# Two fronts of an attention kernel: another engine for the root, another way to turn queries and keys, and new instruction lists

**Trace summary.** One profiled execution on the slowest core, in us unless ns is written; L12 is line 12 of the kernel. 1 busy time (PEld: TensorE's weight loads), 2 busy tenths in 40 slices (PEclk: granted clock), 3 DMA queues, 4 the chain that ended last, 5 costly groups with the idle time before them and its releaser, 6 DMA issues.

```text
span 490.0 us, 16203 instructions
## 1 busy us (share of the span) xinstructions
PE 434.9 (89%) x6323; PEld 247.6 (51%) x6323; DVE 342.8 (70%) x944; ACT 335.8 (69%) x442; POOL 198.9 (41%) x482
## 2 busy tenths in 40 slices
PE   0417688899999999999998999999999999999998
PEld 0204244444654546457444464466554457667775
DVE  1799998775175764968787269728764757978866
ACT  0125489989789899976989957998889784051010
POOL 4567657787058751620438021512212501612101
PEclk9999599999999999999999999999999999999999
DMA  7531152022103420020003200100000200110000
GB/s 193 146 44 44 43 82 62 1 57 59 22 3 44 45 46 3 3 51 7 3 13 44 46 3 7 44 11 1 8 7 2 46 12 3 33 25 1 11 1 13
DMA packets 47530, 15.81 MB, mean 32 GB/s; under 512 B 40536, under 2 KB 46816, under 8 KB 47456
## 3 DMA queue, kind: packets, MB, share of 16 engines
q1 hardware_dynamic: 44032, 12.10, 13.0%
q10 hardware_dynamic: 3424, 2.68, 1.9%
HBM read 4.15 MB, written 1.05 MB: 11 GB/s over the span
## 4 chain that ended last, share of the span: by engine, by line
PE 52%; DVE 17%; POOL 11%; issue 8%; ACT 8%; DMA 2%; SPq 1%; ACTq 0%; DVEq 0%; POOLq 0%
PE psum L1140 17%; ACT prob L978 8%; PE psum L1111 7%; PE psum L1120 6%; PE psum L1247 5%; PE psum L1236 5%; PE psum L1105 3%; DVE qe_g L1470 2%; PE psum L1206 2%; DVE early L1376 1%; PE psum L1153 1%; DVE early L1372 1%; PE psum L1171 1%; DVE qe_g L1467 1%; PE psum L1224 1%
## 5 line engine op out<-in xcount | busy, mean ns | idle before, releaser
L978 ACT ACTIVATE prob<-psum 128x1024 f32<-128x1024 f32 (+3 forms) x352 | 300.5, 941 | 67.6 <-PE psum L1111 67.0
L1140 PE MATMUL psum<-prob,V 128*32 128x256 f32 (+3 forms) x3040 | 167.6, 350 | 10.0 <-POOL prob L912 5.0
L1140 PEld LDWEIGHTS psum<-prob,V 128*32 128x32 f32 x3040 | 81.6, 110 | 63.1 <-issue 33.9
L1111 PE MATMUL psum<-qT,kT 32*128 32x256 f16 (+3 forms) x1520 | 91.8, 255 | 23.0 <-DMA qT<-qe_g 11.0
L1111 PEld LDWEIGHTS psum<-qT,kT 32*128 32x128 f16 x1520 | 33.2, 92 | 90.0 <-issue 75.3
L912 POOL TENSOR_SCALAR_AFFINE_SELECT prob<-prob 128x512 f32<-128x512 f32 x64 | 43.2, 693 | 38.9 <-ACT prob L978 38.3
L1120 PE MATMUL psum<-band,identb 128*128 128x320 bf16 x279 | 39.8, 299 | 0.0
L930 POOL TENSOR_SCALAR frs<-fmv 128x1 f32<-128x1 f32 x16 | 3.2, 201 | 77.4 <-DVE fmv L1615 77.2
L1120 PEld LDWEIGHTS psum<-band,identb 128*128 128x128 bf16 x279 | 26.9, 98 | 10.3 <-DVE X L1489 0.2
L1247 PE MATMUL psum<-t2T,h1p 128*128 128x512 f16 x128 | 30.3, 380 | 0.0
L1236 PE MATMUL psum<-early,t1T 128*128 128x256 f16 x256 | 30.1, 273 | 0.0
(11 more groups left out here) (213 smaller groups left out, 632.1 us busy)
## 6 DMA issues: line engine op xcount, KB each, us to landing
X<-in_L_attn_hidden_dram SPq DMA_DIRECT2D x8, 128.0 KB, 5.8
early<-in_L_ffn_expert_w_dram ACTq DMA_DIRECT2D x1, 1024.0 KB, 7.0
out_dram<-X SPq DMA_DIRECT2D x16, 64.0 KB, 1.5
rope<-in_rope_dram SPq DMA_DIRECT2D x1, 256.0 KB, 3.6
early<-in_L_ffn_shared_w_dram ACTq DMA_DIRECT2D x2, 128.0 KB, 9.3
qT<-qe_l SPq DMA_TRANSPOSE x16, 2.4
kT<-ke_g SPq DMA_TRANSPOSE x8, 3.0
qT<-qe_g SPq DMA_TRANSPOSE x8, 2.7
```

Source lines behind the costliest of these rows:

```text
L978: act.activation(d, src, ACT.Exp, scale=float(HD) ** -0.5 * QSCALE ** -2).then_inc(exp_done, 1)
L1111: ins = pe.matmul(psum[:, at[m] + c:at[m] + c + w], kT[a][rows, t % kept[a], g, :], query_rows(a, b, g, rows, q, w), start=(a == G and k = ...
L1140: ins = pe.matmul(o[32 * m:32 * m + 32, at + q:at + q + w], V[a][:, t % kept[a], V_AT[g]:V_AT[g] + 32], prob[:, n % NP, m, c:c + w], start ...
```

**Timings so far.**

| what | value |
|---|---|
| time, median of 3 runs | 493.1 us (492.89 to 494.01) |
| profiled execution, its own time | 491.7 us |
| its span | 490.0 us |
| PE busy | 434.9 us (89%), with the fill matmuls |
| DVE busy | 342.8 us (70%) |
| ACT busy | 335.8 us (69%) |
| POOL busy | 198.9 us (41%) |
| PE busy from 100 to 200, 200 to 300 and 300 to 400 us | 96.08, 95.17 and 96.24 us |

**Computes.**

```python
def qk_norm(x):
    return x * jax.lax.rsqrt(jnp.mean(x * x, axis=-1, keepdims=True) + EPS)
...
q, k = (rope(q, BASE_L), rope(k, BASE_L))
q, k = (qk_norm(q), qk_norm(k))
k, v = (repeat_kv(k), repeat_kv(v))
...
mask = (diff >= 0) & (diff < WIN)
return merge_heads(sdpa(q, k, v, mask)) @ wo
```

**Change tried.** Two of the sixteen fronts, that of the first global block and that of the last local one (`TURNED`), are done otherwise. Their root is computed on VectorE in eleven chained steps; TensorE turns their queries and keys by matmuls with the identity, and ScalarE copies them out of PSUM. The other fourteen fronts stay as they were. In the product of queries and keys TensorE waits for them once for each block, not once for each unit, and in the product with V the wait for the projection comes once for each block. KNOBS and all of PULL have new values, and the lists of all engines are drawn anew from them.

```diff
-KNOBS = {"half1": 2530, "half0": 4064, "whole": 0.09, "look": 0.02, "merge": 0.81, "stay": 779}
+KNOBS = {"half1": 1813, "half0": 6192, "whole": 0.26, "look": 0.01, "merge": 0.64, "stay": 5}
...
 BLOCKS = [(0, 2), (2, 2), (4, 2), (6, 2), (8, 2), (10, 2), (12, 2), (14, 2)]
 NB = len(BLOCKS)
+TURNED = ((G, 0), (L, NB - 1))
 NP = 4
 SCORE_PAIRS = 3
 PE, DVE, POOL, ACT_E, SP = range(5)
 HOP = (0.22, 0.1, 0.08, 0.2, 2.6)
 CLOCK_WINDOW, CLOCK_DROP, CLOCK_RISE = 3.41, 0.49, 0.85
+NEWTON = (4.7, 4.2)
...
-        op((DVE, "proj", a, b), (2.7, 1.6), (PE, "proj", a, b), (POOL, "weights"), *old(DVE, "split", a, p), *old(POOL, "ksplit", a, p),
+        split_before = [(DVE, "split", a, p), (POOL, "ksplit", a, p)] if b else []
+        op((DVE, "proj", a, b), (2.7, 1.6), (PE, "proj", a, b), (POOL, "weights"), *split_before,
            *([(PE, "pv", L, o, KVH - 1, 0)] if o >= 0 and not g else []))
-        op((POOL, "proj", a, b), (4.7, 4.2), (DVE, "proj", a, b), *old(DVE, "split", a, p), *old(POOL, "ksplit", a, p))
-        op((POOL, "ksplit", a, b), (2.47, 1.35), (POOL, "proj", a, b), *old(SP, "kT", a, p))
-        op((DVE, "split", a, b), (2.95, 1.6), (POOL, "proj", a, b), *old(SP, "qT", a, p))
-        op((SP, "kT", a, b), 1.2, (POOL, "ksplit", a, b), *([("Q", L, o, KVH - 1, 0)] if o >= 0 and not g else []))
+        keys_read = [] if not b else [(PE, "kturn", a, p)] if (a, p) in TURNED else [(SP, "kT", a, p)]
+        queries_read = [] if not b else [(PE, "qturn", a, p)] if (a, p) in TURNED else [(SP, "qT", a, p)]
+        keys_old = [("Q", L, o, KVH - 1, 0)] if o >= 0 and not g else []
         o = b - Q_KEPT[a]
-        op((SP, "qT", a, b), 1.2 if g or count(b) == 1 else 2.4, (DVE, "split", a, b),
-           *([("Q", a, o, *units_of(a, o)[-1])] if o >= 0 else []))
+        queries_old = [("Q", a, o, *units_of(a, o)[-1])] if o >= 0 else []
+        if (a, b) in TURNED:
+            op((DVE, "root", a, b), (2.25, 2.1), (DVE, "proj", a, b))
+            op((POOL, "ksplit", a, b), (2.6, 1.4), (DVE, "root", a, b), *keys_read)
+            op((DVE, "split", a, b), (2.6, 1.5), (DVE, "root", a, b), *queries_read)
+            for name, half, old_use in (("kturn", (POOL, "ksplit", a, b), keys_old), ("qturn", (DVE, "split", a, b), queries_old)):
+                op((PE, name, a, b), (0.47, 0.24), half,
+                   bank=[((ACT_E, name, a, b), -0.47 * (count(b) - 1 - i)) for i in range(count(b))])
+                op((ACT_E, name, a, b), (0.94, 0.47), (PE, name, a, b), *old_use)
+            return
+        op((POOL, "proj", a, b), NEWTON, (DVE, "proj", a, b), *split_before)
+        op((POOL, "ksplit", a, b), (2.47, 1.35), (POOL, "proj", a, b), *keys_read)
+        op((DVE, "split", a, b), (2.95, 1.6), (POOL, "proj", a, b), *queries_read)
+        op((SP, "kT", a, b), 1.2, (POOL, "ksplit", a, b), *keys_old)
+        op((SP, "qT", a, b), 1.2 if g or count(b) == 1 else 2.4, (DVE, "split", a, b), *queries_old)
...
+        def keys_free(eng, a, b):
+
+            if (a, b) in TURNED:
+                wait_full(eng, ("kturn", a, b), count(b) - 1)
+            elif keys_turned(a, b):
+                eng.wait_ge(kT_in[a], keys_turned(a, b))
+
+        def queries_free(eng, a, b):
+
+            if (a, b) in TURNED:
+                wait_full(eng, ("qturn", a, b), count(b) - 1)
+            elif turned(a, b):
+                eng.wait_ge(qT_in[a], turned(a, b))
+
...
+            def key_turn(a, b):
+                s, t, old = ("kturn", a, b), first(b) % kept[a], ring_before(b)
+                if a == L and old >= 0:
+                    act.wait_ge(qk_done, 2 * UNIT[(L, old, KVH - 1, 0)] + 2)
+                for i in range(count(b)):
+                    wait_full(act, s, i)
+                    act.copy(kT[a][:, t + i].rearrange("p g k -> p (g k)"), bank(s, i)).then_inc(free(s, i), 1)
+
+            def query_turn(a, b):
+                s, old = ("qturn", a, b), b - Q_KEPT[a]
+                if old >= 0:
+                    act.wait_ge(qk_done, 2 * UNIT[(a, old, *units_of(a, old)[-1])] + 2)
+                o = qT[a][:, b % Q_KEPT[a]]
+                for i in range(count(b)):
+                    wait_full(act, s, i)
+                    d = o[:, i] if a == G else o[:, :, P * i:P * i + P]
+                    act.copy(d, bank(s, i).rearrange("p (g q) -> p g q", g=KVH)).then_inc(free(s, i), 1)
+
...
+            def key_turn(a, b):
+
+                s = ("kturn", a, b)
+                pe.wait_ge(kpart_ready[a], b + 1)
+                for i in range(count(b)):
+                    take(pe, s, i)
+                    for g in range(KVH):
+                        ins = pe.matmul(bank(s, i)[:, P * g:P * g + P], ke[a][:, i, g].rearrange("p r t d -> p (r t d)"), identh[:],
+                                        start=True, stop=True)
+                    ins.then_inc(full(s, i), 1)
+
+            def query_turn(a, b):
+
+                s = ("qturn", a, b)
+                pe.wait_ge(part_ready[a], b + 1)
+                for i in range(count(b)):
+                    take(pe, s, i)
+                    for g in range(KVH):
+                        ins = pe.matmul(bank(s, i)[:, P * g:P * g + P],
+                                        qe[a][:, i, GRP * g:GRP * g + GRP].rearrange("p h t d -> p (h t d)"), identh[:],
+                                        start=True, stop=True)
+                    ins.then_inc(full(s, i), 1)
+
...
-                pe.wait_ge(qT_in[a], turned(a, b))
-                pe.wait_ge(kT_in[a], 16 * (b + 1))
-                if a == L:
-                    pe.wait_ge(wf_in, 16 * 14)
+                if g == 0 and pr == 0 and half != 1:
+                    if (a, b) in TURNED:
+                        wait_freed(pe, ("kturn", a, b), count(b) - 1)
+                        wait_freed(pe, ("qturn", a, b), count(b) - 1)
+                    else:
+                        pe.wait_ge(qT_in[a], turned(a, b))
+                    if keys_turned(a, b):
+                        pe.wait_ge(kT_in[a], keys_turned(a, b))
+                    if a == L and b == 0:
+                        pe.wait_ge(wf_in, 16 * 14)
...
                 if begin:
                     take(pe, s)
+                    wait_freed(pe, ("proj", a, b))
                 o = bank(s)
-                wait_freed(pe, ("proj", a, b))
...
+            def root(a, b):
+
+                v, y, t, q = [x[a][:, 0:count(b) * (H + KVH)] for x in (nv, ny, nt, ss)]
+                dve.wait_ge(ss_ready[a], b + 1)
+                link(dve.tensor_scalar(v, q, QSCALE ** -2 / HD, QSCALE ** -2 * EPS_RMS, ALU.mult, ALU.add))
+                link(dve.tensor_scalar(y.bitcast(I32), v.bitcast(I32), -0.5, MAGIC, ALU.mult, ALU.add))
+                for k in range(3):
+                    link(dve.scalar_tensor_tensor(out=t, in0=v, scalar=-0.5, in1=y, op0=ALU.mult, op1=ALU.mult))
+                    link(dve.tensor_tensor(t, t, y, ALU.mult))
+                    ins = dve.scalar_tensor_tensor(out=y, in0=t, scalar=1.5, in1=y, op0=ALU.add, op1=ALU.mult)
+                    if k < 2:
+                        link(ins)
+                ins.then_inc(ny_ready[a], 1)
+
             def split(a, b):
                 n = count(b)
                 dve.wait_ge(ny_ready[a], b + 1)
                 if b:
-                    dve.wait_ge(qT_in[a], turned(a, b - 1))
+                    queries_free(dve, a, b - 1)
```

More of the change, by code:

```diff
@@ new lines @@
+    "unitg": (304.5, 2371.1, 2887, 18372.9, 578.6, 2870.3, -4994.3, 853.2),
+    "unitl": (-2987.1, 19066.5, 2968.9, 18861.3, 18715.6, 20612.3, 1695.8, -7129.1),
+    "weights": (-4322.8, 17819.7, -6475.9, 1858.2, 18467.7, -7535.7, -7000.4, 18633.5),
+    "frontg": (3283.9, 398.6, 1229.8, -2120.2, -5679.9, -6554.6, -6997, -7994.1),
+    "frontl": (-3290, -2592.1, 18425, 1462.5, -8207.4, -6703.3, 18629.6, -4334.9),
+    "pvg": (141.4, -5902.5, -7092.7, 1101.2, -742, -3126.1, -5019.8, -3443),
+    "pvl": (-3165.9, 19005.3, -3295.1, -8115.1, -2459.8, -8123.5, -7211.4, -7804.5),
@@ new lines @@
+    "oevacg": (2087.1, -7211.4, -3776.4, 1736.2, 19889.7, 18543.7, 61.2, 19127.2),
+    "oevacl": (-5151.1, 18290.8, 19069.5, -7058.2, -5018.6, -2621.9, -6457.6, 21667.3),
+    "closeg": (-2995.8, 18983.8, 1373.7, -6476.8, -3.9, -7535.7, -10586.7, 19438.4),
+    "closel": (-5972.9, 19515.6, 410.9, -9180.5, -7232.6, 18471.8, 2104.1, 17604.4),
+    "norms": (-5979.4, -2205.2, -3191.7, -7337.8, -7191.7, 1766.7, -9356.5, -8066.6),
+    "feed1": (1141.7, 18486.6, -2926.4, 328.9, 3070.9, -4810.8, 18486.6, -7969.8),
@@ L56 @@
+    "feed2": (-7813.6, 715.8, -5932.2, -8617.3, 270.3, 226.9, -7027.3, -2205.2),
 }
@@ L200, in attend @@
             self.power[("E", *u)] = (0.055 + 4 * wide * 0.000832, 0.055 + 2 * wide * 0.000832)
-            op(("Q", *u), whole, (SP, "qT", a, b), (SP, "kT", a, b), earliest=0 if g else LANDED)
```

(19 more changed lines are left out.)

**Predicted.** VectorE was taken to pace the head, TensorE the middle, and a chain through the last local block, beside a nearly full VectorE, the end. 493.1 - 2.5 (head) - 2.0 (tail) = 488.6 us, range 484.5 to 493.5.

**After the run.** Run time went down by 1.5%.

The changed kernel took 486.6 us (median of 4 runs, 485.25 to 487.8), the kernel before 493.56 us beside it. The ratio is 0.9849, with a 95% interval of 0.9827 to 0.9871: 1.5% faster, some 7.5 us.

The account below looks back on a forecast made before the run.

Parts of the forecast that it names:

- The waits: On TensorE: fewer semaphore waits may give a fraction of a microsecond; not counted in the sum.
- the redrawn lists: All engines' new order can move the middle of the kernel by 1 to 3 us either way; not in the sum.
- head: Start, through the first global front: first score 5 us earlier, near 28.3; VectorE paces the next blocks, so 2.5 us counted.
- tail: End, through the last local front: path ends 6.4 us earlier, near 424.6; only VectorE's idle gaps close, about 2 us.
- is conserved and the root is added: At the end, VectorE's feed-forward work of block 6 stays and the root joins it; only idle gaps, about 2 us, close.
- The strongest way to slower: New order opens gaps in the TensorE-bound middle, root delays VectorE at both ends: 495.5 us; slower by over 0.2%, chance 0.14.

**Why the prediction was right, and where its terms were off.**

**The direction, and the total in range.** The forecast was 488.6 us with 484.5 to 493.5; measured were 486.6 us. It had counted 2.5 us for the first front and 2 us for the last. The waits stood at a fraction of a microsecond and outside the sum, and the lists were open by 1 to 3 us either way. Against the kernel before, the gain of 1.5% is made of 0.4% from the fewer waits, 0.1% from the new order with the old way, which the intervals do not tell from nothing, and 1.0% from the shorter way under the new order, most of it from the last front.

**The main cause: a shorter chain through the last local front, in an order in which VectorE was free for it.** Four kernels, with the fewer waits in all of them, show the two parts and their interaction, as a ratio to the kernel before:

| | old way at both fronts | new way at both fronts |
|---|---|---|
| order of before | 0.9962 [0.9944, 0.9981] | 1.0038 [1.0008, 1.0068] |
| new order | 0.9953 [0.9938, 0.9969] | 0.9849 [0.9827, 0.9871] |

In the order of before the new way costs 0.8%; in the new order it gives 1.0%. The order by itself changes nothing measurable. With the last local front alone put back to the root on GpSimd and the DMA transposes, the changed kernel was 0.8% (4.0 us) slower, and its trace shows the last local scores and everything behind them 4.55 us later, without loss on the way. Up to 0.8 us of that are fill matmuls that ran on after the last transpose had landed.

**What the prediction did not see, and where it was lucky.** It priced the two fronts for themselves and the redrawn lists as a term of either sign. The runs show the lists as the condition of the gain: without them the two fronts would have made the kernel 3.8 us slower than the same order with the old way. That the new lists had room at the right place was not argued from any row. The nearness of the total is partly luck as well, since a head forecast too high met a tail and waits forecast too low.

**The tail was undersized: 2 us forecast, 4 us measured.** The failing step was that VectorE's work there "is conserved and the root is added", so that only idle gaps could be closed. It was conserved over the whole kernel, but not in the tail. Before, block 5's feed-forward sums were finished at 435 us, in the middle of it; after, at 408 us. Behind the last local sums of squares VectorE had 57.48 us of work in 72.70 us, and has 49.99 us in 67.00. The room was in the middle, where VectorE was busy 70.80 of 100 us between 200 and 300 us and TensorE was the full one. With the order of before held fixed the step would have been right, and even too kind. There the turned queries and keys lay ready at 428.85, but the last local scores began at 433.41. In TensorE's list they stood behind the close of local block 6, which VectorE reached only after the root, the split and block 5's sums. The stretch behind the last local sums was 74.70 us, for 74.10 with the old way.

The last local scores were forecast near 424.6 and came at 424.69. That is two errors that cancel: the path from the sums to the scores was forecast at 7.3 us and took 8.5, and the sums came 1.1 us earlier.

**The head was oversized: 2.5 us forecast, about 1 us measured by the medians.** The reason given was right: VectorE paces the head (busy 19.23 of 20 us from 40 to 60). The first score came 4.8 us earlier than before, near the 5 us forecast. But with the first front alone put back, the second block's sums of squares were later by only 1.35 us, the span by 1.6 us and the time by 0.17% (0.8 us). Where the last front was on the old way too, the same step made 2.2 us of span and 0.22% (1.1 us). Both ratios are inside the intervals. In the order of before, where the weights' reductions stand ahead of the second front, those sums even came 2.2 us later (34.10 for 31.91).

**The waits were undersized: a fraction of a microsecond forecast, 1.9 us measured, twice.** Put into the kernel before alone, the fewer waits gave 0.38%, and taken from the changed kernel again they cost 0.39%. The forecast took a wait that is already met for almost free. The instruction counts fall by about 400 (16203 to 15799 in the order of before). With the waits back, the changed kernel lost 2.3 us between 118 and 419 us, at a granted clock of 1.00 in both, where TensorE is 94 to 96% busy. The Trainium skill, in the page "Perfetto Trace Analysis", section "Sequencer Loop", says that an engine's sequencer reads its instructions one by one and queues those for the engine. No run here shows what reading one costs: with the waits back, "issue" ended 76.7 us of the idle time in front of the score's weight loads and 36.4 us without them, but that idle time as a whole went only from 80.5 to 76.5 us. How the waits cost their 1.9 us stays open.

**The strongest way to slower was partly real.** It said that the root would delay VectorE at both ends and that the new order would open gaps in the middle. The first half is what the kernel with the order of before and the new way did: 0.8% slower than the same order with the old way. The second half did not happen: TensorE was busy 285.9 us from 100 to 400 us after, and 287.5 before, and the last local sums came 1.1 us earlier with more feed-forward work done.

**What stays open.** The two orders come from two draws with different values, and it was not tried what a draw made for the old way with the new values' room in the tail would give. So "the order alone brings nothing" holds for this order. The head's share is known from traces and unresolved ratios. The root on VectorE and the turning by TensorE were never run apart. By the traces of the last front they share the 5.3 us about evenly: from the sums to the end of the query split it was 8.3 us and is 5.8, and from there to the scores 5.5 and 2.7.

**What to carry to other kernels.**

In this statically ordered kernel, a shorter chain paid only together with an order that had the engine free at that moment. Before pricing such a change, ask how much of that engine's work in the stretch is tied to it, and how much can be moved to where the engine has slack. Test the parts with the order held fixed: one run with the old order and the new way, and one with the new order and the old way, tell the interaction. Waits that repeat one already met can be worth removing on an engine that is 95% busy, even where no row shows them as waiting. Where idle time is padded with fill matmuls, see in the trace whether the fill ends before what it waits for has landed.

**What the runs showed of the hardware that had not been expected.**

Eleven dependent steps of 128x40 on VectorE took 2.5 us (0.23 us from start to start), and the same root on GpSimd 4.8 us, from 20.91 to 25.72. The second kind of turning, sixteen matmuls (eight for the queries, eight for the keys) and four copies, took 2.7 us at each front from the end of the query split to the scores (26.0 to 28.74, and 422.0 to 424.69). In the kernel before it took 4.9 us and 5.5 us by DMA (28.7 to 33.56, 425.6 to 431.09), and 7.0 us in another execution of the same steps (423.9 to 430.83), where the last transpose landed 4.52 us after its start for 3.08.

The eight matmuls that turn the queries took 1.03 us at the first front and 0.62 us at the last, though the profile gives a granted clock of 1.00 for both stretches. TensorE had been idle for 5.34 us before the first eight, and ran fill matmuls until 0.38 us before the last. What makes the difference was not looked into.

Waits already met, two or three repeated for each unit of scores and one for each product with V, cost about 1.9 us in 490, on either of two quite different orders.
